# Attention in a two-layer kernel: row maxima from the scores' own operands, one head per matmul, and a later schedule for scores and turns

## The diff under test

The operands `qm` and `km` and their 28 DMAs per group go. A unit of maxima reads `qb` and `kb`, with 74 rows instead of 50, and its two matmuls stand on the same rows of the array. Scores start five rounds behind instead of three, the transpose of the maxima stands 0.65 rounds later in the list and the turns half a round later.

```diff
-SPAN, LAG = 17, 3
+SPAN, LAG = 17, 5
...
-        jobs += [(t0 + n / 2, 0, "max", G, n) for n in range(33)] + [(t0 + 16.75, 1, "maxima", G, 0)]
+        jobs += [(t0 + n / 2, 0, "max", G, n) for n in range(33)] + [(t0 + 17.4, 1, "maxima", G, 0)]
...
-            jobs += [(t1 + n + 2.1, 4, "take", G, u), (t1 + n + 2.6 + u % 2 / 8, 5, "turn", G, u)]
+            jobs += [(t1 + n + 2.1, 4, "take", G, u), (t1 + n + 3.1 + u % 2 / 8, 5, "turn", G, u)]
...
-                load_for_maxima(0)
                 load_group(0)
-                load_for_maxima(1)
                 load_v(0)
                 for G in range(1, NG):
                     load_group(G)
                 for G in range(NGB):
                     put_maxima(G)
-                    if G + 2 < NGB:
-                        load_for_maxima(G + 2)
...
                         if n == 0:
-                            pe.wait_ge(S[f"mload{G % 2}"], MLOADS * 16 * (G // 2 + 1))
-                        elif n == 32:
                             pe.wait_ge(S[f"load{g}"], LOADS * 16 * (b + 1))
...
                             for i in range(2):
-                                mm = pe.matmul(out[:, i * HALF:(i + 1) * HALF],
-                                               qm[G % 2][64 * i:64 * i + MK, pair, t * P:(t + 1) * P],
-                                               km[G % 2][64 * i:64 * i + MK, pair, h * HALF:(h + 1) * HALF], start=True, stop=True)
+                                j = 2 * pair + i
+                                mm = pe.matmul(out[:, i * HALF:(i + 1) * HALF], qb[g][0:QK, j, t * P:(t + 1) * P],
+                                               kb[g][0:QK, j, h * HALF:(h + 1) * HALF], start=True, stop=True)
```

More of the change, by code:

```diff
@@ L442, in phase_attention @@
     QK = 9 * AD + 2
-    MK = 6 * AD + 2
     LOADS = 3 * (1 + 3 + 3) + 3
-    MLOADS = AG * 6 + 4
     NGB = B * NG
@@ L453, in phase_attention @@
         kb = [sb(f"b_k{g}", [P, AG, L], bf16) for g in range(NG)]
-        qm = [sb(f"b_qm{g}", [P, 2, L], bf16) for g in range(2)]
-        km = [sb(f"b_km{g}", [P, 2, L], bf16) for g in range(2)]
         v_b = [sb("b_v", [P, NT, AH, 32]), K["xn_T"][:, :].rearrange("p (t h e) -> p t h e", t=NT, h=AH)]
@@ L469, in phase_attention @@
         acc = ps("b_acc", [P, HALF])
-        S = Signals(nc, ctx, "b", "load0 load1 load2 load3 mload0 mload1 vload0 vload1 mput small_full small_read out_read "
+        S = Signals(nc, ctx, "b", "load0 load1 load2 load3 vload0 vload1 mput small_full small_read out_read "
                     "score_full score_read sum_done acc_read maxp neg mrow mhi mres1 mmid mres2 mparts rec exn half done ones")
@@ L521, in load_group @@
                     sp.dma_start(qx[g][72:74, :, :], d["q_mask"][:, b:b + 1, L:QW].to_broadcast([2, AG, EXTRA])).then_inc(ld, 16)
[L523 to L540, removed]
                 def load_v(b):
```

## The computation

```python
def reference(...):
    xn = _layernorm(x)                       # x: 4 x 1024 x 128
    s = mamba(xn)                            # two scans, forward and backward
    g = silu(attention(xn))                  # 16 heads of 8 values, the part that the change touches
    x = x + s * g
    ...                                      # second layer: retention, soft experts

def attention(x):
    logits = einsum('bqhd,bkhd->bhqk', q * scale, k)
    def masked_attn(tok_mask):
        l = where(key_mask, logits, -inf)
        return einsum('bhqk,bkhd->bqhd', softmax(l), v)
    # every query takes the softmax over the keys of its own class,
    # the first 5 tokens take the mean of both classes
```

## The kernel as it stood

| what | before |
|---|---|
| time, median of 3 runs | 2868.59 us (2867.59 to 2874.52) |
| profiled execution | 2863.7 us, span 2861.9 us |
| TensorE matmuls (PE) busy | 2210.2 us (77%) |
| VectorE (DVE) busy | 1912.6 us (67%) |
| ScalarE (ACT) busy | 1498.8 us (52%) |
| GpSimd (POOL) busy | 803.1 us (28%) |
| from 1020 to 1660 us, in each 80 us: PE busy | 76.4 to 77.6 us |
| the same: DVE busy; ACT busy | 65.4 to 67.1 us; 56.8 to 58.9 us |
| 860 to 940 us: PE busy, mean granted clock | 24.76 us, 0.50 |

### Its profile

How to read it: one execution, slowest core, us unless ns; L and a number is a source line. 1 busy time by engine, 2 the same in 40 slices (tenths; PEclk the granted TensorE clock), 3 DMA queues, 4 the chain that set the end, 5 groups by cost and what they waited for, 6 DMA issues and landing times. The chain is left out here.

```text
span 2861.9 us, 38263 instructions
## 1 busy us (share of the span) xinstructions
PE 2210.2 (77%) x13573; PEld 1057.6 (37%) x13604; DVE 1912.6 (67%) x2366; ACT 1498.8 (52%) x2184; POOL 803.1 (28%) x645
## 2 busy tenths in 40 slices
PE   3417767676743699999999993499998688869998
PEld 2302222222210122222222221256665466656666
DVE  3529979898966488888888851677665499961111
ACT  2424344343410477777777773254545499973333
POOL 2205545454560000000000000334232288870000
PEclk8658989787885799999999997599999899989999
DMA  2314233232323112121111002000000300000000
GB/s 86 132 36 141 98 118 114 90 117 90 112 74 96 38 43 76 39 63 52 52 63 50 21 2 73 0 2 2 1 2 1 74 1 1 1 1 5 8 8 11
DMA packets 70962, 142.69 MB, mean 50 GB/s; under 512 B 28384, under 2 KB 37384, under 8 KB 67208
## 3 DMA queue, kind: packets, MB, share of 16 engines
q1 hardware_dynamic: 70792, 140.45, 15.0%
HBM read 121.99 MB, written 17.99 MB: 49 GB/s over the span
## 5 line engine op out<-in xcount | busy, mean ns | idle before, releaser
L678 ACT ACTIVATE b_probs<-b_score 128x512 f32<-128x512 f32 x1056 | 556.5, 602 | 328.8 <-PE b_score L617 314.8
L708 DVE TENSOR_REDUCE b_mpart<-b_small 128x2 f32<-128x1024 f32 x512 | 603.6, 1222 | 185.0 <-PE b_small L593 183.7
L1113 POOL TENSOR_TENSOR m_hc<-m_hs,m_crow 128x1024 f32<-128x1024 f32 x128 | 323.4, 2529 | 351.5 <-DVE m_hs L1094 162.1
L617 PE MATMUL b_score<-b_q,b_k 77*128 77x512 bf16 x1024 | 320.6, 388 | 38.9 <-DMA b_qx<-b_mparts 35.0
L1026 PE MATMUL m_y<-m_hc,ident 128*128 128x512 f32 x512 | 283.1, 682 | 31.5 <-POOL m_hc L1113 26.9
L1094 DVE TENSOR_TENSOR_SCAN m_hs<-m_da,m_bb 128x1024 f32<-128x1024 f32 x128 | 292.7, 2287 | 15.9 <-POOL m_hc L1113 11.6
L593 PE MATMUL b_small<-b_km,b_qm 50*128 50x512 bf16 x1024 | 209.0, 405 | 56.5 <-DMA b_qm<-q_mask 37.5
L1010 PE MATMUL m_bb<-m_bparts,m_pick 96*128 96x512 bf16 x256 | 88.9, 437 | 145.4 <-DVE m_hs L1094 120.0
L1060 ACT ACTIVATE m_da<-m_dt,m_aneg 128x1024 f32<-128x1024 f32 x128 | 141.1, 1141 | 103.4 <-DVE m_hs L1094 89.9
L593 PEld LDWEIGHTS b_small<-b_km,b_qm 50*128 50x128 bf16 x1024 | 49.2, 93 | 361.1 <-issue 245.8
L1688 PE MATMUL e_l<-phi,xn_T 128*128 128x256 f32 x512 | 130.0, 398 | 60.8 <-DVE e_e L1727 47.9
(11 more groups left out here) (281 smaller groups left out, 3618.6 us busy)
## 6 DMA issues: line engine op xcount, KB each, us to landing
m_crow<-bc_rows SPq DMA_DIRECT2D x128, 512.0 KB, 3.6
b_k<-k_parts SPq DMA_DIRECT2D x48, 192.0 KB
b_q<-q_parts SPq DMA_DIRECT2D x144, 64.0 KB
v_tiles<-a_vb SPq DMA_DIRECT2D x4, 2048.0 KB, 6.4
b_v<-v_tiles SPq DMA_DIRECT2D x2, 2048.0 KB, 8.2
xn_T<-v_tiles SPq DMA_DIRECT2D x2, 2048.0 KB, 8.2
q_parts<-a_spq SPq DMA_DIRECT2D x4, 768.0 KB, 3.9
k_parts<-a_spk SPq DMA_DIRECT2D x4, 768.0 KB, 5.4
```

What stands on the lines that cost most here:

```text
L617: mm = pe.matmul(out[:, :], kb[g][0:ROWS, j, t * P:(t + 1) * P], qb[g][0:ROWS, j, h * HALF:(h + 1) * HALF], start=True, stop=True)
L678: ac.activation(probs[:, m % 8, :], score[m % 3][:, :], ACT.Exp).then_inc(S["score_read"], 1)
L708: ve.tensor_reduce(mpart[:, s2, i:i + NT + 1:NT, h], src[:, :].rearrange("p (i n) -> p i n", i=2), AX.X, ALU.max).then_inc(S["small_read"], 1)
L1113: nc.gpsimd.tensor_tensor(hc[:, k % 2, :], hs[:, k % 2, :], c_row[:, k % RING, :], ALU.mult)\
```

## Timing with the edit

The edit hardly moved the run time (+0.46%).

The changed kernel takes 2880.56 us (median of 6 runs, 2878.22 to 2885.02) against 2867.78 us before (6 runs): a ratio of 1.0046, 95% interval 1.0035 to 1.0056. It is slower by about 13 us; the prediction was 2861 us. The spans of the two profiled executions differ by 14.8 us.

What follows compares the result with a forecast made beforehand. TensorE sets the pace in steady attention, busy about 77 of every 80 us, so added matmul time counts in full. The terms 25 + 4 - 37 = -8 us gave 2861 us, range 2836 to 2900.

Steps and rivals of the forecast that it cites:

- 25 us for longer rounds: Steady attention: one head per matmul makes each round a net 0.1 us longer, over 240 shared rounds about 25 us.
- a few (4) us lost on small buffers: Later maxima and turns end some operand waits but hold one of two small buffers the next maxima want: 4 us lost.
- 37 us won at the start: At the start, first scores about 31 us earlier without two queued loads, plus some 6 us from escaping the half clock.
- without refills: Steady round: maxima and scores of one shape run as eight matmuls, so three refills go, 0.33 us.
- the strongest way to the other side: Refills stay between maxima and scores, rounds grow by 0.43 us, 240 cost 103 us: 2938 us; chance of slower 0.31.
- rounds that escape the half clock: At the start, the first rounds should avoid the half clock, a gain of some 6 us.

## Review

### Why the prediction was wrong

The change was forecast at -8 us and measured at +13 us (2880.56 against 2867.78 us, ratio 1.0046). The sum had three terms: 25 us for longer rounds, a few (4) us lost on small buffers, and 37 us won at the start. A run with the new operands and the old places of scores, turns and maxima's transpose takes the sum apart. The terms for rounds and start gave -12 us for it, and it measured 0.9992 of the time before, about -2 us. The later places were to cost 4 us on top of that, and cost about 15 by the ratios, 13 by the spans of the two traces. So of the 21 us that the forecast missed, about half lies in the places and half in the other two terms, the start above all.

**Main cause.** The later places of the turns and of the maxima's transpose made the change slower. With the maxima made from the scores' operands but the old places kept, the kernel takes 0.9992 of the time before (0.9983 to 1.0002); with the new places it takes 1.0046. That is 0.54%, about 15 us. Two small PSUM buffers serve the maxima and the transposes. In its new place a transpose stands between the two pairs of maxima of one round, with no sum between, and takes one buffer; the second pair then waits until VectorE has read the first, 1.23 us. The trace has four such waits in each group, 0.78, 0.45, 0.77 and 0.45 us, 2.45 us together. With the transposes moved once more, behind the second pair, and the scores still starting five rounds behind, these waits turned into four of 0.24 us, the group fell from 52.55 to 51.10 us and the time to 0.9985 of before.

**The step that failed** is the sentence that the later turns end some waits for their operands but hold a buffer that the next maxima want, "I count a few us lost". The mechanism was right and its price was never worked out. The marked waits that ended were 1.74 us in a group (0.92, 0.41, 0.41), the ones that came 2.71 (the four, and 0.26 for ScalarE), and sums that wait for ScalarE's copy add 0.3. Of the 45.9 us by which 14 groups grew, 16.5 came with the new places (52.55 against 51.37 us a group). About 4 us of this came back at the start, where fewer rounds lie ahead of the second group's transpose, so the places cost some 13 us in the trace where the prediction had 4. The trace before had what it took to see this: the reduction takes 1.22 us and can start only when its pair is done, some 0.6 us after the pair began, so the second pair has to wait until about 1.9 us; a pair, two scores and a turn fill about 1.5 us of TensorE's time.

**The places cost more with the new operands.** Alone, on the old operands, they add 0.57 us to a group and 0.25% to the time; on top of the new ones 52.55 - 51.37 = 1.18 us. The four waits are 0.1 us longer each, since two heads one after the other finish a pair later; the remaining 0.2 us stays open.

**Rounds: right.** It was forecast that two heads one after the other cost two more passes a round, 0.43 us, but that maxima and scores, being of one shape, would run without refills (0.11 us that TensorE loses at each change between matmuls on half the rows and on all of them), which leaves a net 0.1 us. The round went from 2.71 to 2.83 us. With the maxima cut to 64 rows, passes and columns alike, the refills came back: 3.14 us. As three refills of a round did go, the strongest way to the other side, a round longer by 0.43 us and 2938 us, did not come. The Trainium skill, TensorEngine Tiling (Array Packing), section Tiling Modes, says that changing the tiling mode drains TensorE; the trace agrees that such a change costs time, about 0.10 us each at full clock, and does not show whether it is a drain. In 14 groups the longer rounds make 14 x 16 x 0.12 = 27 us; the new operands at the old places make 29, as a wait of 0.23 us ahead of the third turn comes with them. The prediction had 25.

**Start: right in kind, about 7 us short.** The first scores were forecast 31 us earlier, because the DMA that writes the first maxima into their operands no longer queues behind two loads, and 6 us more were forecast for rounds that escape the half clock. The first scores came 27.3 us earlier. With the two loads put back ahead of that DMA they came 25.4 us later than in the changed kernel and the span grew by 26.1 us, so the queue was the cause. It had held the DMA for 32 us; but without it the maxima themselves were ready only 3.2 us later than before, and TensorE was busy with the second group's maxima for another 1.7 us. The first rounds did not escape the half clock, as the prediction had them do: they ran on it for about 8 us instead of 13. With the new operands at the old places, where it also lasted 8 us, the stretch from the first scores to the second group's transpose is 0.7 us shorter than before, though each of its 13.75 rounds is 0.12 us longer; by these numbers the clock gave back some 2 us of the 6 (an estimate). The 4.6 us that the changed kernel gains in that stretch are mostly the schedule's: on the old operands it makes the stretch 4.1 us shorter, with the half clock lasting as long as before.

**What cancelled.** The new operands alone are worth nothing here: 29 us paid in the groups (14 x 2.10), 27 us won once at the start.

### What to carry to other kernels

When work of another kind takes a turn in a small ring of buffers, write out for its new place who uses the ring next and when the reader before it is done; moving it away from one wait can put a longer one behind it, and both can be read from the rows at hand. Packing two matmuls into half the rows saves less than a pass if their neighbours use the whole array, since every change of shape opens a gap of about 0.1 us here; in this round the packing saved 0.12 us instead of 0.43. Count such gaps as well as passes. When a queue is cleared, ask what holds the work next: here the data itself was ready 3 us later. A gain at the start is won once, a tenth of a microsecond in a round is paid hundreds of times.

### What the runs showed of the hardware

A weight load hides behind the matmul ahead of it also when both use the same rows: in the steady round after, matmuls of 512 columns on 74 and 77 rows follow each other at 0.21 to 0.22 us, though a load of their weights takes 0.098 us on average. The Trainium skill, TensorE: Matmul & The Clock Gate, section Part 3, says that weight loads overlap with matmuls in flight only when the row group differs. The trace differs from that sentence (the same section also lets a load into a background weight buffer go ahead, which would fit). The gap shows where matmuls on 64 rows and on 77 follow each other. PE's loads and matmuls of the kernel after, in order of time:

```profile
1208.56 0.11 PEld L564 LDWEIGHTS b_small<-b_k,b_q 74*128 74x128 bf16 x2 [0.84 <-issue]
1208.57 0.60 PE L564 MATMUL b_small<-b_k,b_q 74*128 74x512 bf16 x2
1208.79 0.32 PEld L587 LDWEIGHTS b_score<-b_q,b_k 77*128 77x128 bf16 x2
1209.01 0.60 PE L587 MATMUL b_score<-b_q,b_k 77*128 77x512 bf16 x2
```

The scores' weights load from 1208.79 us on, 0.22 us ahead of their matmuls, while the maxima run until 1209.17. With the maxima on 64 rows the scores' weights load only 0.01 us ahead of their matmuls at 1207.88:

```profile
1207.87 0.11 PEld L587 LDWEIGHTS b_score<-b_q,b_k 77*128 77x128 bf16 x2 [0.42 <-issue]
```

Whether the late load or something else makes up the gap, no run shows.

In the run with the maxima on 64 rows the granted clock stayed at 0.50, the lower level of 1.2 GHz, until about 993 us, with PE shown busy nearly throughout from 930 us on; the changed kernel was at 1.00 (2.4 GHz) from about 937 us. The table of windows of both, the run on 64 rows first (columns: us, then busy us of PE, PEld, DVE, ACT and POOL, granted clock, DMA share, GB/s):

```profile
950.00:960.00 10.00, 10.00 (x30) 1.11 (x22) 3.68 (x3) 3.57 (x7) 0.00 (x0) 0.50 0.00 0
```

```profile
950.00:960.00 10.00, 9.91 (x59) 2.81 (x57) 8.57 (x8) 7.70 (x17) 0.00 (x0) 1.00 0.00 0
```

It is one execution of each, and no run was made to find the reason. Counted from the first scores, the clock rose after about 8 us in three kernels with the maxima on 74 rows, after about 14 us in the fourth (the transposes behind the second pair), and after about 62 us in the run on 64 rows.
